# Cluster stage: the order of the aggregate's copy on ScalarE, and one VectorE operation in place of four copies for the output's block matrix

**Trace summary.** The page is one execution under the profiler, slowest core; times in us unless marked ns, Lnnn a source line. Parts: engine busy times, 40 slices in busy tenths (PEclk is TensorE's granted clock), DMA queues, the critical chain, the costliest instruction groups (busy, mean ns, idle before and its releaser), DMA issues. The chain is left out here.

```text
span 9192.2 us, 166994 instructions
## 1 busy us (share of the span) xinstructions
PE 7978.2 (87%) x47797; PEld 3852.4 (42%) x47797; DVE 6005.1 (65%) x11949; ACT 5144.7 (56%) x8164; POOL 2023.5 (22%) x2821
## 2 busy tenths in 40 slices
PE   2988999999999999996989989997777999879988
PEld 0324555555555555553222235542223444434443
DVE  6346777777777777775444456664446777767776
ACT  2985777777777777775766632222113444434444
POOL 0003444444444444443332212220000000000000
PEclk9998999999999999998998889998888999989998
DMA  7663343333333333332998899999992121021220
GB/s 268 202 189 99 108 121 117 107 107 119 121 106 108 115 120 111 107 107 76 272 284 266 267 259 310 308 301 285 284 284 65 44 55 47 22 64 32 55 55 28
DMA packets 1122543, 1376.87 MB, mean 150 GB/s; under 512 B 122482, under 2 KB 930482, under 8 KB 1103666
## 3 DMA queue, kind: packets, MB, share of 16 engines
q1 hardware_dynamic: 855280, 1149.86, 42.1%
q0 software_dynamic: 30672, 110.12, 4.5%
q10 hardware_dynamic: 236530, 116.22, 4.2%
HBM read 605.65 MB, written 483.26 MB: 118 GB/s over the span
## 5 line engine op out<-in xcount | busy, mean ns | idle before, releaser
L658 DVE TENSOR_REDUCE at_mx<-at_psS 128x2 f32<-128x512 f32 x2888 | 1891.8, 686 | 110.9 <-PE at_psS L483 40.1
L581 ACT ACTIVATE at_pr<-at_psT 128x1024 f32<-128x1024 f32 x1444 | 1440.7, 1026 | 461.5 <-PE at_psT L493 461.5
L483 PE MATMUL at_psS<-at_ks,at_qs 96*128 96x256 bf16 x5776 | 1002.0, 275 | 47.7 <-DVE at_mx L658 3.2
L493 PE MATMUL at_psT<-at_qs,at_ks 98*128 98x256 bf16 x5776 | 874.9, 273 | 38.8 <-DMA at_qs<-at_nmt 38.1
L1203 PE MATMUL cv_ps<-cv_hin,cv_band 128*128 128x390 f32 x2304 | 773.9, 495 | 79.4 <-POOL cv_band L1191 69.4
L505 PE MATMUL at_psO<-at_pr,at_vs 128*32 128x256 f32 x11552 | 773.6, 385 | 2.1 <-ACT at_pr L581 2.1
L1241 DVE TENSOR_TENSOR cv_z<-cv_d,cv_hin 64x1152 f32<-64x1152 f32 x384 | 548.7, 1429 | 294.8 <-ACT cv_d L1220 288.8
L483 PEld LDWEIGHTS at_psS<-at_ks,at_qs 96*128 96x128 bf16 x5776 | 481.2, 98 | 553.8 <-DVE at_mx L658 431.1
L1326 PE MATMUL ct_ps<-ct_zin,ct_w 96*96 96x512 f32 x1024 | 551.9, 701 | 163.5 <-DVE ct_out L1355 135.5
L493 PEld LDWEIGHTS at_psT<-at_qs,at_ks 98*128 98x128 bf16 x5776 | 530.1, 97 | 259.2 <-issue 197.4
L1504 PE MATMUL cl_ps_p<-cl_g,cl_wvt 97*128 97x512 f32 x1024 | 621.8, 693 | 0.3 <-DVE cl_vc L1712 0.2
(11 more groups left out here) (217 smaller groups left out, 13530.1 us busy)
## 6 DMA issues: line engine op xcount, KB each, us to landing
at_qs<-at_parts SPq DMA_DIRECT2D x2166, 64.0 KB, 2.5
at_ks<-at_parts SPq DMA_DIRECT2D x2166, 64.0 KB, 2.5
cv_hin<-hidden SPq DMA_DIRECT2D x192, 594.0 KB, 5.4
hidden_sum<-cv_z ACTq DMA_DIRECT2D x192, 576.0 KB, 6.8
ct_zin<-hidden_sum SPq DMA_DIRECT2D x126, 768.0 KB, 16.8
hidden<-ex_hida SPq DMA_DIRECT2D x72, 1056.0 KB, 5.8
at_ys<-y_normed POOLq DMA_DIRECT2D x152, 384.0 KB, 5.4
stats_xin<-x SPq DMA_DIRECT2D x24, 2048.0 KB, 7.2
```

The costliest lines, as they stand in the source:

```text
L483: mm = nc.tensor.matmul(psS[:, u % 2, (h % 2) * TOK:(h % 2 + 1) * TOK], qs[0:KQ, m, h, b * TOK + nt * P:b * TOK + nt * P + P], ks[0:KQ, m, ...
L493: mm = nc.tensor.matmul(psT[:, u % 2, h % 2, kt * TOK:(kt + 1) * TOK], ks[0:KM, m, h, b * TOK + kt * P:b * TOK + kt * P + P], qs[0:KM, m, ...
L581: nc.scalar.activation(pr[:, u].rearrange("p h k n -> p h (k n)"), psT[:, u % 2, :, :], ACT.Exp).then_inc(t_exp, 1)
L658: nc.vector.tensor_reduce(mx[:, 2 * hp:2 * hp + 2, b * 2 + nt], psS[:, u % 2, :].rearrange("p (h k) -> p h k", h=2), AX.X, ALU.max).then_i ...
```

**Timings so far.**

| what | value |
|---|---|
| time, median of 3 runs | 9203.42 us (9200.89 to 9213.81) |
| the profiled execution: own time, span | 9193.74 us, 9192.2 us |
| busy share of the span: TensorE, VectorE, ScalarE | 87%, 65%, 56% |
| window 7000 to 8000 us (cluster stage): busy us of TensorE, VectorE, ScalarE | 910.59, 735.33, 478.33 |
| the same window: granted TensorE clock | 0.94 |
| three neighbouring windows of 17.1 us from 7007 us: granted clock | 0.85, 1.00, 0.95 |
| the same three windows: TensorE busy us | 16.01, 15.17, 15.61 |
| window 7000 to 8000 us: output projection L1597, TensorE busy us, instructions | 36.5, 236 |
| whole kernel: squares of the cluster stage L1629, four a step | 512 |

**Reference program.**

```python
centers = pool(f)                      # 4 per fold and head, by max
cos = einsum('bmc,bnc->bmn', l2norm(centers), l2norm(pts))
sim = sigmoid(beta + alpha * cos)
mask = one_hot(argmax(sim, axis=1))    # each point to one centre
sim = sim * mask
agg = (einsum('bnc,bmn->bmc', v, sim) + value_centers) / (mask.sum(-1) + 1.0)
out = einsum('bmc,bmn->bnc', agg, sim)
out = einsum('bchw,oc->bohw', unfold(out), Wp) + bp
```

**Modification.** ScalarE's copy to agg moves ahead of the logarithm and exponential of the norms. The output projection is written into all four quarters of the partitions of ps_s, and VectorE makes gbd with one operation: the projection, times the reciprocal count, times a pattern of ones and zeros (odd). So the count too is made on all 128 partitions: stack grows from 32 to 128 columns, and aggt, cnt and rc to 128 partitions. The one-time clearing of gbd goes, and one small load is added.

```diff
+    odd = (np.arange(P)[:, None] // 32 % 2 == np.arange(2)[None]).astype(np.float32)
-    c_stack=np.tile(np.eye(32, dtype=np.float32), (P // 32, 1))
+    c_stack=np.tile(np.eye(32, dtype=np.float32), (P // 32, P // 32)), c_odd=odd
...
-        stack = sb("stack", [P, HM])
+        stack, odd = sb("stack", [P, P]), sb("odd", [P, 2])
-        cnt, rc = sb("cnt", [HM, 1]), sb("rc", [HM, 1])
-        aggt = sb("aggt", [K1, HM + 1])
+        cnt, rc = sb("cnt", [P, 1]), sb("rc", [P, 1])
+        aggt = sb("aggt", [P, HM + 1])
...
 # TensorE
-  nc.tensor.matmul(ps_s[0:K1, 0:HM], agg[:, 0:K1], stack[:], start=True, stop=True)
-  nc.tensor.matmul(ps_s[0:HM, HM:HM + 1], stack[:], agg[:, K1:K1 + 1], ...).then_inc(S["at_mm"], 1)
+  nc.tensor.matmul(ps_s[0:K1, 0:HM], agg[:, 0:K1], stack[:, 0:HM], start=True, stop=True)
+  nc.tensor.matmul(ps_s[:, HM:HM + 1], stack[:], agg[:, K1:K1 + 1], ...).then_inc(S["at_mm"], 1)
...
   after(pe, S["nums"], 2, i - 1, 2)
   for f in range(F):
-      mm = nc.tensor.matmul(ps_s[0:HM, 0:C], num[:, f, :], wpt[:, f, :], start=(f == 0), stop=(f == F - 1))
+      for q in range(Q):
+          mm = nc.tensor.matmul(ps_s[q * HM:(q + 1) * HM, 0:C], num[:, f, :], wpt[:, f, :],
+                                start=(f == 0), stop=(f == F - 1), skip_group_check=True)
   mm.then_inc(S["gg_mm"], 1)
...
 # ScalarE
+  if Ck:
+      after(act, S["agg_mm"], 1, i - 1, 1)
+      nc.scalar.copy(agg[:], ps_s[:, 0:K1 + 1]).then_inc(S["agg_sb"], 1)
   if Bk:
       after(act, S["n_max"], 1, i, 1)
       nc.scalar.activation(rn[:], rn[:], ACT.Ln, scale=SC).then_inc(S["logged"], 1)
       after(act, S["logged"], 2, i, 2)
       nc.scalar.activation(rn[:], rn[:], ACT.Exp, bias=lnsc[:], scale=-0.5).then_inc(S["n_rn"], 1)
   if Ck:
-      after(act, S["agg_mm"], 1, i - 1, 1)
-      nc.scalar.copy(agg[:], ps_s[:, 0:K1 + 1]).then_inc(S["agg_sb"], 1)
-  if Ck:
       after(act, S["at_mm"], 1, i - 1, 1)
-      nc.scalar.copy(aggt[:], ps_s[0:K1, 0:HM + 1]).then_inc(S["at_sb"], 1)
+      nc.scalar.copy(aggt[:], ps_s[:, 0:HM + 1]).then_inc(S["at_sb"], 1)
...
-  if Ck:
-      after(act, S["gg_mm"], 1, i - 1, 1)
-      after(act, S["rc_sb"], 1, i - 1, 1)
-      after(act, S["o_mm"], 2, i - 1)
-      for q in range(Q):
-          last = nc.scalar.activation(gbd[q * HM:(q + 1) * HM, q % 2, :], ps_s[0:HM, 0:C], ACT.Copy, scale=rc[:])
-      last.then_inc(S["gbd_sb"], 1)
...
 # VectorE, between pool_max(6) and the cosines' scaling
+  if Ck:
+      after(dve, S["gg_mm"], 1, i - 1, 1)
+      after(dve, S["rc_sb"], 1, i - 1, 1)
+      after(dve, S["o_mm"], 2, i - 1)
+      nc.vector.scalar_tensor_tensor(out=gbd[:], in0=ps_s[:, 0:C].unsqueeze(1).to_broadcast([P, 2, C]), scalar=rc[:],
+                                     in1=odd[:].unsqueeze(2).to_broadcast([P, 2, C]),
+                                     op0=ALU.mult, op1=ALU.mult).then_inc(S["gbd_sb"], 1)
```

More of the change, by code:

```diff
@@ L76, in constants @@
     first = np.broadcast_to(np.arange(NC1, 0, -1, dtype=np.float32), (P, 64, NC1)).copy()
-    return dict(c_sel=sel, c_stack=np.tile(np.eye(32, dtype=np.float32), (P // 32, 1)), c_pairs=pairs, c_fold=fold, c_batch=batch, c_same=same, c_headc=headc, c_first=first, c_ident=ident, c_groups=groups, c_centre=centre, c_mean=mean)
+    return dict(c_sel=sel, c_stack=np.tile(np.eye(32, dtype=np.float32), (P // 32, P // 32)), c_odd=odd, c_pairs=pairs, c_fold=fold, c_batch=batch, c_same=same, c_headc=headc, c_first=first, c_ident=ident, c_groups=groups, c_centre=centre, c_mean=mean)
 class Env:
@@ L1457, in _ @@
                      (wpo[:], a["L1_conv_Wp"]), (bp[:], column(a["L1_conv_bp"])),
-                     (same[:], a["c_same"]), (headc[:], a["c_headc"]), (stack[:], a["c_stack"]), (first[:], a["c_first"]),
+                     (same[:], a["c_same"]), (headc[:], a["c_headc"]), (stack[:], a["c_stack"]), (odd[:], a["c_odd"]), (first[:], a["c_first"]),
                      (alpha[:], a["L1_conv_sim_alpha"].rearrange("(o n) -> o n", o=1).to_broadcast([P, 1])),
@@ L1486, in _ @@
         def _(pe):
-            pe.wait_ge(w_in, 14 * 16)
+            pe.wait_ge(w_in, 15 * 16)
             for w in (wfc, wvc):
@@ L1493, in _ @@
             mm.then_inc(prep_mm, 1)
-            pe.wait_ge(prep, 7)
+            pe.wait_ge(prep, 6)
             for b in range(B):
@@ L1582, in step @@
                         pe.nop().then_inc(e.passed, 1)
-                        nc.tensor.matmul(ps_s[0:K1, 0:HM], agg[:, 0:K1], stack[:], start=True, stop=True)
-                        nc.tensor.matmul(ps_s[0:HM, HM:HM + 1], stack[:], agg[:, K1:K1 + 1], start=True, stop=True).then_inc(S["at_mm"], 1)
+                        nc.tensor.matmul(ps_s[0:K1, 0:HM], agg[:, 0:K1], stack[:, 0:HM], start=True, stop=True)
+                        nc.tensor.matmul(ps_s[:, HM:HM + 1], stack[:], agg[:, K1:K1 + 1], start=True, stop=True).then_inc(S["at_mm"], 1)
                     if A:
@@ L1589, in step @@
                         for f in range(F):
-                            mm = nc.tensor.matmul(ps_s[:, f * HM:(f + 1) * HM], wvt[:, f * P:(f + 1) * P], aggt[:, 0:HM], start=True, stop=True)
+                            mm = nc.tensor.matmul(ps_s[:, f * HM:(f + 1) * HM], wvt[:, f * P:(f + 1) * P], aggt[0:K1, 0:HM], start=True, stop=True)
                         mm.then_inc(S["av_mm"], 1)
@@ L1614, in _ @@
             act.preload_act_table_set("natural_log_exp_and_others")
-            act.wait_ge(prep, 7)
+            act.wait_ge(prep, 6)
             for b in range(B):
@@ L1693, in _ @@
             nc.vector.memset(onesb[:], 1.0).then_inc(prep, 1)
-            nc.vector.memset(gbd[:], 0.0).then_inc(prep, 1)
             nc.vector.memset(lnsc[:], float(0.5 * np.log(SC))).then_inc(prep, 1)
-            dve.wait_ge(w_in, 14 * 16)
+            dve.wait_ge(w_in, 15 * 16)
             dve.wait_ge(prep_mm, 1)
@@ L1700, in _ @@
             nc.vector.tensor_copy(wpt[:].rearrange("c f k -> c (f k)"), ps_s[:, 0:F * C]).then_inc(prep, 1)
-            dve.wait_ge(prep, 7)
+            dve.wait_ge(prep, 6)
             for b in range(B):
@@ L1797, in step @@
                         after(dve, S["at_sb"], 1, i - 1, 1)
-                        nc.vector.tensor_scalar(cnt[:], aggt[0:HM, HM:HM + 1], 1.0, None, ALU.add).then_inc(S["cnt_sb"], 1)
+                        nc.vector.tensor_scalar(cnt[:], aggt[:, HM:HM + 1], 1.0, None, ALU.add).then_inc(S["cnt_sb"], 1)
                         after(dve, S["cnt_sb"], 1, i - 1, 1)
```

**Predicted.** It took TensorE's standing still in the cluster stage's 128 steps as what counts: 128 x (0.82 + 0.31) = 144 us saved, 9 us left for the clock, 9203 - 144 + 9 = 9068 us, range 9040 to 9112 us.

**Outcome.** Faster: a run takes 2.9% less time than it did.

| | before | after |
|---|---|---|
| median, 4 runs each | 9202.15 us (9191.23 to 9213.81) | 8931.03 us (8926.16 to 8943.92) |
| ratio, 95% interval | | 0.9709 (0.9694 to 0.9724) |
| the profiled execution's span | 9192.2 us | 8924.6 us |

The kernel is 271 us faster; 135 us was forecast. The spans differ by 267.6 us. All of it lies in the cluster stage: from the first to the last of the 128 copies to aggt it takes 2183.3 us before and 1914.1 us after, 269.2 us less.

What follows compares the result with a forecast made beforehand.

Steps and rivals of the forecast that it cites:

- the first wait: Cluster stage, TensorE waiting for the aggregate's copy before the transposing matmuls: 48.5 us over 59 steps, 0.82 us a step removed.
- The second wait: Cluster stage, TensorE waiting for the block matrix before the output matmuls: 18.0 us over 59 steps, 0.31 us a step removed.
- That the order, not the work, made the first wait: ScalarE copied the aggregate at 7123.88, behind the exponential, though its matmuls ended at 7122.37; placed ahead, it removes 0.82 us.
- A denser TensorE could be granted a little less: Cluster stage: the granted clock dips for part of every third step; some 9 us were added for a lower clock.
- That sixteen projections cost about what four did: Output projection: sixteen matmuls in four column groups estimated at 0.54 us a step, against 0.62 for four; nothing counted.
- VectorE's operation at 0.35 us: Making the block matrix: one VectorE operation over 192 elements, estimated at 0.35 us, replaces four ScalarE copies, 1.33 us in sequence.

**Why the prediction was right about the cause of the waits and wrong about the clock.**

The main cause of the 271 us is the copy of the aggregate, moved ahead on ScalarE: with this copy moved alone the kernel took 8986 us against 9167 (ratio 0.9794), and its steps were about 200 us shorter in all. It counts twice. TensorE no longer stands still before the transposing matmuls, so that each of 122 steps is 1.03 us shorter (126 us), and the stretches at half clock that this pause brought are gone (74 us). The block matrix, made by one VectorE operation, adds 65 us on top of it; with it alone, the copy left where it was, nothing could be told (ratio 0.9998, 0.9978 to 1.0017): in its trace the steps at full clock were 0.53 us shorter, but 38 steps instead of 30 had a stretch at half clock, and those were as long as before.

The prediction took 0.82 us a step for the first wait of TensorE, for the aggregate's copy before the transposing matmuls, and 0.31 us for the second, for the block matrix before the output matmuls, 144 us in all, left 9 us for a clock that might be granted less, and came to 9068 us, 135 us faster; the kernel took 8931 us. Of the 136 us between, some 83 are the clock's, 21 the first wait's and 26 the second's.

- **That the order, not the work, made the first wait: right.** The copy fitted into the gap ahead of the logarithm, and the wait went from 48.5 us in 59 steps to 1.0 us in a window of the same length.
- **"A denser TensorE could be granted a little less, and I leave some 9 us for it": this step failed, in its sign.** No row or run shows the 9 us. Before, 30 of 122 steps held a stretch of about 6.8 us at the lower clock and took 18.69 us instead of 16.24. After, no step holds one: 74 us gained where 9 were to be lost. The stretches were not a price of much work but followed a pause: each began 1.8 to 2.5 us after the end of a pause of 0.82 us. With the pause merely filled by a useless matmul, all waits kept, the steps stayed at 16.24 us and the profiled execution had no stretch (9100 us against 9167, ratio 0.9936); with the copy put back, and so the pause, in the changed kernel, 38 were there again. A step's idle time in all does not decide it: at full clock it was 1.27 us in this kernel with 38 stretches and 1.26 us in the one with the filled pause. The Trainium skill's page "TensorE: Matmul & The Clock Gate", in its section "A second HAM failure mode: psum-queue depth-cycling", reports of another kernel that frequent short idle times between groups of matmuls made the clock go back and forth. The trace agrees: from 7000 to 7800 us the granted clock is 0.94 before the change and 1.00 after it.
- **The first wait at 0.82 us a step: too small.** With the copy moved alone the step was 1.03 us shorter. The profile counts TensorE as idle only from the modelled end of the projection ahead (unit 4 of eight). Without the wait the transposing matmuls start 0.16 us before that end, and the way from the start of unit 4 to the start of unit 5 fell from 2.36 to 1.33 us.
- **The second wait at 0.31 us a step: too small.** 18.0 us were spread over 59 steps, but only 41 of them waited, 0.44 us each. In steps with a half-clock stretch the projection that runs beside the copies (unit 7) took 2.08 us and hid them. Once all steps run at full clock, all of them gain: from 15.21 us with the copy moved alone to 14.67 with both edits, 0.54 us. The last tenth of a microsecond is again what a list of idle times leaves out.
- **That sixteen projections cost about what four did: right.** They took 0.55 us a step, and the four 0.52 us in a step at full clock; the 0.62 us of the prediction is a mean over steps at both clocks. They overlap, as the sixteen aggregate matmuls already did. The Trainium skill's page "TensorE: Matmul & The Clock Gate" says in "Part 3: Packing small matmuls — row/col tiling" that small matmuls at different tile positions of the array run concurrently. The trace agrees, with the 0.55 us for sixteen of them in four column groups.
- **VectorE's operation at 0.35 us: it took 0.42 us**, and in the steady steps nothing waited for it, for it ended half a microsecond before the projection beside it.

The sum as it should have been, from the steps: 122 x 1.03 for the copy's order = 126 us, 122 x 0.54 for the block matrix = 65 us, 30 x 2.45 for the clock = 74 us; 265 of the 269 us by which the stage is shorter.

**What to carry to other kernels.**

Where TensorE's granted clock dips at regular places, look at what the engine did just before the dips. If each follows a pause and the change takes that pause away, it can be worth its own length and the dips' too. Such a theory can be tested without touching the dependences, by filling the wait with work that is thrown away. And a wait's mean over steps of two kinds is no forecast for the kind that will be left: read it, and the distance from start to start around it, in the steps that remain.

**What the runs showed of the hardware that had not been expected.**

A pause of 0.82 us, in a stream in which TensorE is busy for nine tenths of the time, was enough to bring 6.8 us at half clock, though not each time: it came in every one of 122 steps, and 30 of them had the stretch (38 in the kernel with the block matrix on VectorE and the copy where it was). Pauses of 0.4 to 0.5 us before the output matmuls, in every step of the kernel with the copy moved alone, brought none. Where between these the border lies, and what picks the steps, was not tried. Nor is it known how many stretches other executions had, for one trace of each kernel was read. The spread of the whole times does not tell, since the stages ahead of the cluster, which no edit touches, vary too: the first copy to aggt began at 6987.0 us in the trace of before and at 6926.5 us in that of the kernel with the filled wait.
